# Destination one-hots for four edge tiles at a time from a row in PSUM, eight kept, and GpSimd's gather loop written out

## The diff under test

Three things are done. VectorE puts the numbers 0 to 255 once into PSUM bank 7, and the destinations are kept relative to the first node of their tile's (first) window, so that a one-hot no longer depends on the window. One operation then makes the one-hots of four tiles (or, in a group with border tiles, of two and two), into eight buffers in place of four. GpSimd's loop over the 160 tiles is written out in full: each gather reads its index straight from `src_index`, and the copies of indices, the wait for them and the `fence` increments are gone. A later `iota` on GpSimd and its conversion fall away, and some buffers move.

```diff
+        dst_in_pair = keep("dst_in_pair", [P, ET])
-        onehot_dst_r = at(X_AT + 12288, "onehot_dst_r", [P, 4, 2, P], F32R)
+        onehot_dst_r = at(X_AT + 12288, "onehot_dst_r", [P, 8, 2, P], F32R)
...
-            g.iota(iota_int3[:], pattern=[[1, NP]], base=0, channel_multiplier=0).then_inc(iota3_int, 1)
...
-            def gathers(j):
-                for r in range(2 * EPW):
-                    t = 2 * EPW * j + r
-                    need(g, edge_z_ready, t - 7)
-                    at_ = r % 16
-                    if r % 4 == 0:
-                        g.sem_inc(fence, 1)
-                        g.tensor_copy(gather_index[:, at_:at_ + 4], src_index[:, bass.ds(t, 4)]).then_inc(gather_index_ready, 1)
-                        need(g, gather_index_ready, 8 * j + r // 4 + 1)
-                    g.sem_inc(fence, 1)
-                    g.indirect_dma_start(gathered(r), None, x3_table[:, :],
-                                         bass.IndirectOffsetOnAxis(ap=gather_index[:, at_:at_ + 1], axis=0)).then_inc(
-                                             rows_gathered[r % 8], 16)
-                    if r % 4 == 0 and not (isinstance(j, int) and j == 0 and r < 4):
-                        attr_lo(4 * j + r // 8, (r // 4) % 2)
-            window_loop(g, gathers)
+            for t in range(ET):
+                need(g, edge_z_ready, t - 7)
+                g.indirect_dma_start(gathered(t), None, x3_table[:, :],
+                                     bass.IndirectOffsetOnAxis(ap=src_index[:, t:t + 1], axis=0)).then_inc(rows_gathered[t % 8], 16)
+                if t % 4 == 0 and t > 0:
+                    attr_lo(t // 8, (t // 4) % 2)
...
-            v.wait_ge(iota3_int, 1)
-            nc.vector.tensor_copy(iota_nodes[:], iota_int3[:]).then_inc(iota3_ready, 1)
+            nc.vector.tensor_copy(psum_bank[7][:, 0:2 * P], iota_nodes[:, 0:2 * P]).then_inc(pair_iota_ready, 1)
...
+            def dst_onehots(j, r):
+
+                t = 2 * EPW * j + r
+                need(v, message_summed, t - 4)
+                ahead = j + 1 if isinstance(j, int) and r == 2 * EPW else j if isinstance(j, int) else None
+                counts = [len(shifts(ahead, (r + i) % (2 * EPW))) for i in range(4)]
+                step = 4 if counts == [1] * 4 else 2
+                for i in range(0, 4, step):
+                    cols = counts[i] * P
+                    shape = [P, step, cols]
+                    nc.vector.tensor_tensor(onehot_dst_r[:, r % 8 + i:r % 8 + i + step].rearrange("p t a f -> p t (a f)")[:, :, 0:cols],
+                                            psum_bank[7][:, 0:cols].unsqueeze(1).to_broadcast(shape),
+                                            dst_in_pair[:, bass.ds(t + i, step)].unsqueeze(2).to_broadcast(shape), ALU.is_equal)
+
             def edges_lo(j):
                 for r in range(2 * EPW):
                     t = 2 * EPW * j + r
-                    need(v, message_summed, t - 3)
-                    ws = shifts(j, r)
-                    nc.vector.tensor_scalar(onehot_dst_r[:, r % 4, 0:len(ws)].rearrange("p a f -> p (a f)"),
-                                            iota_nodes[:, bass.ds((2 * j + ws[0]) * P, len(ws) * P)], dst_f32[:, bass.ds(t, 1)],
-                                            None, ALU.is_equal)
...
+                    if r % 4 == 3 and not (isinstance(j, int) and t + 1 >= ET):
+                        dst_onehots(j, r + 1)
...
+            dst_onehots(0, 0)
             window_loop(v, edges_lo)
```

More of the change, by code:

```diff
@@ L233, in build @@
         gate_weights = keep("gate_weights", [P, NT, NE])
-        gather_index = keep("gather_index", [P, 16], I32)
+        gather_index = keep("gather_index", [P, 1], I32)
         one_plus_eps = keep("one_plus_eps", [P, 2])
@@ L304, in build @@
         edge_attr_split = at(W_AT + NODE + 4096, "edge_attr_split", [P, 2, 2, D], F32R)
-        edge_z_row = at(X_AT, "edge_z_row", [P, D])
+        edge_z_row = at(X_AT + 4096 + 6144, "edge_z_row", [P, D])
         messages = at(X_AT + 4096, "messages", [P, 2, 2, D], F32R)
         message_whole = at(X_AT + 4096 + 4096, "message_whole", [P, D])
-        onehot_dst_r = at(X_AT + 12288, "onehot_dst_r", [P, 4, 2, P], F32R)
+        onehot_dst_r = at(X_AT + 12288, "onehot_dst_r", [P, 8, 2, P], F32R)
         w_edge_split = at(FREE + 8192, "w_edge_split", [P, 2, D], F32R)
@@ L314, in build @@
         x3_spill = nc.dram_tensor("x3_spill", [NT, P, D], F32)
-        iota_int3 = at(G_AT + 16384, "iota_int3", [P, NP], I32)
         bias1_gamma1 = at(XSP_AT, "bias1_gamma1", [P, 2, 2 * D])
@@ L319, in build @@
         vectors2_last = at(X_AT + 8192, "vectors2_last", [P, 3, D])
-        y1_or_m = at(X_AT, "y1_or_m", [P, 2 * D])
+        y1_or_m = at(X_AT + 16384, "y1_or_m", [P, 2 * D])
         y2_or_y = at(X_AT + 4096, "y2_or_y", [P, D])
-        x3_for_h0 = at(X_AT + 16384, "x3_for_h0", [P, D])
-        x3_plus_y2 = at(X_AT + 18432, "x3_plus_y2", [P, D])
+        x3_for_h0 = at(X_AT, "x3_for_h0", [P, D])
+        x3_plus_y2 = at(X_AT + 2048, "x3_plus_y2", [P, D])
         x3_for_residual = at(X_AT + 14336, "x3_for_residual", [P, D])
@@ L401, in build @@
         w_edge_loaded = sem("w_edge_loaded")
-        iota3_int = sem("iota3_int")
-        iota3_ready = sem("iota3_ready")
+        pair_iota_ready = sem("pair_iota_ready")
         table_rows_ready = sem("table_rows_ready")
@@ L598, in _ @@
             load_attr(3, 1)
-            sp.wait_ge(iota3_ready, 1)
             for i in range(4):
@@ L763, in _ @@
                         g.sem_inc(fence, 1)
-                        g.tensor_copy(gather_index[:, 0:1], src_index[:, bass.ds(t, 1)]).then_inc(gather_index_ready, 1)
-                        g.wait_ge(gather_index_ready, GEN_G + d * ET + t + 1)
+                        g.tensor_copy(gather_index[:], src_index[:, bass.ds(t, 1)]).then_inc(gather_index_ready, 1)
+                        g.wait_ge(gather_index_ready, d * ET + t + 1)
                         g.sem_inc(fence, 1)
                         g.indirect_dma_start(gathered_rows[:, 0], None, x3_table[:, :],
-                                             bass.IndirectOffsetOnAxis(ap=gather_index[:, 0:1], axis=0)).then_inc(rows_gathered[0], 16)
+                                             bass.IndirectOffsetOnAxis(ap=gather_index[:], axis=0)).then_inc(rows_gathered[0], 16)
                 g.wait_ge(edge_window_copied, GEN_W + NT)
@@ L1152, in violations @@
                 v.wait_ge(bounds_f32_ready, 1)
+                nc.vector.scalar_tensor_tensor(dst_in_pair[:], bounds_f32[:, 0, :], 0.0, dst_f32[:], ALU.max, ALU.subtract)
                 nc.vector.tensor_tensor(violation_flags[:, 0, :], dst_f32[:], bounds_f32[:, 0, :], ALU.is_lt)
@@ L1157, in violations @@
                 v.wait_ge(dve_setup, 5)
+                nc.vector.tensor_scalar(dst_in_pair[:], dst_in_pair[:], -1.0, None, ALU.mult)
                 nc.vector.tensor_reduce(violation_sums[:, 0:1], violation_flags[:], axis=AX.XY, op=ALU.add).then_inc(violations_ready, 1)
@@ L1517, in _ @@
             l2_norm(NT - 1, 1)
-            v.wait_ge(iota3_ready, 1)
+            v.wait_ge(pair_iota_ready, 1)
             v.wait_ge(x3_stored, 16 * NT)
@@ L1969, in scatter @@
                         if whole(r):
-                            last = nc.tensor.matmul(psum_bank[4 + w % 2], onehot_dst_r[:, r % 4, i].bitcast(F32),
+                            last = nc.tensor.matmul(psum_bank[4 + w % 2], onehot_dst_r[:, r % 8, i].bitcast(F32),
                                                     message_whole[:], start=first, stop=final)
                         else:
-                            nc.tensor.matmul(psum_bank[4 + w % 2], onehot_dst_r[:, r % 4, i], messages[:, r % 2, 0], start=first, stop=False)
-                            last = nc.tensor.matmul(psum_bank[4 + w % 2], onehot_dst_r[:, r % 4, i], messages[:, r % 2, 1], start=False,
+                            nc.tensor.matmul(psum_bank[4 + w % 2], onehot_dst_r[:, r % 8, i], messages[:, r % 2, 0], start=first, stop=False)
+                            last = nc.tensor.matmul(psum_bank[4 + w % 2], onehot_dst_r[:, r % 8, i], messages[:, r % 2, 1], start=False,
                                                     stop=final)
```

## The computation

```python
src, dst = (edge_index[0], edge_index[1])
edge_emb = edge_attr @ W_edge + b_edge                  # 20000 x 128 times 128 x 512
msg = jax.nn.relu(node_feats[src] + edge_emb)
aggr = jax.ops.segment_sum(msg, dst, num_segments=N)
h = (1.0 + eps) * node_feats + aggr
# then two linear layers with layer norm and gelu, a residual, and a two-layer MLP
```

## Baseline

| | before |
|---|---|
| median of three runs (lowest to highest) | 1594.35 us (1593.55 to 1594.88) |
| profiled execution: its own time, its span | 1597.49 us, 1595.8 us |
| busy in the span: TensorE, VectorE, ScalarE, GpSimd | 93%, 58%, 31%, 25% |
| stretch of the edge tiles, read from the trace | about 1030 to 1310 us of the span |
| granted TensorE clock over the span | 0.971 |

### Profiler output for the unedited kernel

One profiled execution on the slowest core, in us unless ns is written; L12 is line 12 of the kernel. 1 busy time (PEld: TensorE's weight loads), 2 busy tenths in 40 slices (PEclk: granted clock), 3 DMA queues, 4 the chain that ended last, 5 costly groups with the idle time before them and its releaser, 6 DMA issues.

```text
span 1595.8 us, 20268 instructions
## 1 busy us (share of the span) xinstructions
PE 1476.8 (93%) x6718; PEld 1153.8 (72%) x6718; DVE 927.9 (58%) x1561; ACT 499.6 (31%) x852; POOL 398.6 (25%) x570
## 2 busy tenths in 40 slices
PE   6989999999999999999999899498989878999995
PEld 4668887887887887878878688355555547878884
DVE  7666514343243333333355566589999975897554
ACT  7760312122122132222232211044544442332210
POOL 1001000100101010013001122477777752442111
PEclk9999799999999999999999999799999998999997
DMA  2010212122122121152531101377777753100111
GB/s 108 1 67 40 79 55 91 39 98 112 53 99 102 49 104 54 39 219 107 202 119 53 34 33 40 117 223 226 221 231 220 219 151 112 40 27 27 40 40 47
DMA packets 52367, 157.17 MB, mean 98 GB/s; under 512 B 7888, under 2 KB 8400, under 8 KB 49488
## 3 DMA queue, kind: packets, MB, share of 16 engines
q1 hardware_dynamic: 33104, 93.41, 17.0%
q0 software_dynamic: 19200, 62.93, 12.0%
HBM read 124.86 MB, written 31.46 MB: 98 GB/s over the span
## 4 chain that ended last, share of the span: by engine, by line
PE 67%; DVE 11%; issue 9%; POOL 8%; DMA 2%; ACT 2%; POOLq 0%; DVEq 0%; ACTq 0%; SPq 0%
PE banks L1849 13%; PE banks L1851 13%; PE banks L1850 13%; PE banks L1914 11%; POOL gathered L751 3%; PE banks L1801 3%; PE banks L1837 3%; POOL gathered_more L751 3%; PE banks L1947 3%; DMA gathered_more<-x_table,gather_index 2%; PE banks L1712 1%; PE banks L1818 1%; PE banks L1867 1%; DVE banks L1545 1%; PE banks L2041 1%
## 5 line engine op out<-in xcount | busy, mean ns | idle before, releaser
L1849 PE MATMUL banks<-w_first,x_agg_split 128*128 128x512 f32 x400 | 160.5, 401 | 4.5 <-DVE x_agg_split L1474 2.5
L1851 PE MATMUL banks<-w_first,x_agg_split 128*128 128x512 f32 x400 | 156.8, 392 | 0.0
L1850 PE MATMUL banks<-w_first,x_agg_split 128*128 128x512 f32 x400 | 156.6, 391 | 0.0
L698 POOL DMA_DIRECT2D g_spill<-g_out x40 | 21.9, 546 | 494.4 <-DVE r_out L1356 457.2
L1849 PE MATMUL banks<-w_hi,split 128*128 128x512 f32 x320 | 132.5, 414 | 11.0 <-DVE split L1586 5.9
L1849 PE MATMUL banks<-w_second,h_transposed 128*128 128x512 f32 x320 | 125.6, 393 | 7.0 <-DVE h_transposed L1345 7.0
L1851 PE MATMUL banks<-w_hi,split 128*128 128x512 f32 x320 | 127.9, 400 | 0.0
L1850 PE MATMUL banks<-w_lo,split 128*128 128x512 f32 x320 | 127.6, 399 | 0.0
L1851 PE MATMUL banks<-w_second,h_transposed 128*128 128x512 f32 x320 | 125.4, 392 | 0.0
L1850 PE MATMUL banks<-w_second,h_transposed 128*128 128x512 f32 x320 | 125.0, 391 | 0.0
L1351 DVE TENSOR_TENSOR h_nodes<-banks,bias_first 128x512 f32<-128x512 f32 x40 | 27.6, 691 | 143.5 <-PE banks L1851 135.2
(11 more groups left out here) (241 smaller groups left out, 3324.8 us busy)
## 6 DMA issues: line engine op xcount, KB each, us to landing
w_stage<-in_w_dram SPq DMA_DIRECT2D x8, 2048.0 KB, 8.0
g_spill<-g_out POOLq DMA_DIRECT2D x40, 256.0 KB, 2.3
r_spill<-r_out POOLq DMA_DIRECT2D x40, 256.0 KB, 2.6
g_raw<-g_spill SPq DMA_DIRECT2D x8, 1280.0 KB, 8.2
r_ring<-r_spill SPq DMA_DIRECT2D x40, 256.0 KB, 2.7
edge_attr_raw<-in_edge_attr_dram SPq DMA_DIRECT2D x40, 256.0 KB, 2.6
w_raw<-in_w_dram SPq DMA_DIRECT2D x32, 256.0 KB, 4.0
x_for_residual<-x_spill SPq DMA_DIRECT2D x20, 256.0 KB, 2.6
```

Of the source, the lines that this page charges most:

```text
L1849: nc.tensor.matmul(out, xh[:, c], wh[:, k, :], start=start and k == 0, stop=False)
L1850: nc.tensor.matmul(out, xh[:, c], wl[:, k, :], start=False, stop=False)
L1851: last = nc.tensor.matmul(out, xl[:, c], wh[:, k, :], start=False, stop=stop and k == KT - 1)
```

## Measured

Faster: a run takes 1.8% less time than it did.

The kernel after takes 1567.76 us (median; 1563.73 to 1571.08) against 1594.14 us before: ratio 0.9824, interval 0.9802 to 0.9845, so 1.8% faster. Its profiled execution took 1571.08 us, 26.4 us less than that of before.

The account below looks back on a forecast made before the run. VectorE and GpSimd were taken to bound the edge tiles, with GpSimd and TensorE setting the pace afterwards. Saving 0.68 us in each of 40 groups makes 27 us, from 1594 to 1567 us, range 1552 to 1580 us.

Parts of the forecast that it names:

- GpSimd's term: GpSimd, edge tiles: copy and wait, 0.98 us per four tiles, go; 0.30 us of issue returns; 27 us over 40 groups.
- two paces, 6.95 and 6.27 us: GpSimd's time for four edge tiles: 6.95 us before the change, 6.27 us forecast after it.
- VectorE's term: VectorE, edge tiles: one-hots fall from 2.15 to 0.89 us in four tiles, its work from 6.58 to about 5.3 us.
- Both engines had to be relieved together: Edge tiles: VectorE (26.33 of 27.8 us busy) and GpSimd (21.46 us, hardly waiting) are full at once, so both need relief.
- TensorE's 6.19 us in four tiles: TensorE, edge tiles: 6.19 us for four tiles sets the pace after the change, together with GpSimd's 6.27 us.
- The way to a slower kernel: TensorE's chain: one-hots and weight split standing bare make four tiles 7.57 us, the kernel 1619 us; chance of slower 0.03.

## Review

### Why the prediction was right

The main cause: a group of four edge tiles was paced by GpSimd, which spent 0.98 us in it on copying gather indices and waiting for its own copy. With that gone (and 0.30 us of issue back in its place) the group went from 6.88 to 6.20 us, 40 times, which is 27.2 us from the first gather to the last; the whole kernel went from 1594.14 to 1567.76 us. The gain came in full only because VectorE, 0.3 us behind GpSimd, got its room at the same time.

- GpSimd's term. Forecast: 0.98 us go, 0.30 us of issue come back, 0.68 us for each of 40 groups, 27 us, 1567 us. Measured: 6.88 - 6.20 = 0.68 us and 27.2 us. Its two paces, 6.95 and 6.27 us, were each 0.07 us too long, as they came from a stretch with slower groups in it; only their difference counted. A group took 6.88 us in the written-out part of the old loop as well, so the gain is that of the copy and its wait, not of writing the loop out. That the increments of `fence` might have been part of the 0.30 us was left open; the gap was 0.30 us without them, so they cost nothing there.
- VectorE's term. Forecast: the one-hots fall from 2.15 to 0.89 us in four tiles; measured 0.89 us. But VectorE's work was to fall from 6.58 to about 5.3 us in four tiles, and it fell to 22.70 / 4 = 5.68 us. The sum took whole record lengths off; the trace's records on VectorE overlap the next one by about 0.08 us, so ten operations less in 16 tiles saved some 0.2 us less for each four than their lengths say, and the rest of the 0.36 us was not traced. It cost the forecast nothing, since GpSimd's 6.20 us led.
- "Both engines had to be relieved together" was right for one side only. The new one-hots alone gained nothing (1596.04 against 1595.23 us, ratio 1.0005): GpSimd's group stayed at 6.88 us. The written-out loop alone gained 15.4 us (1579.87 us, ratio 0.9907), and there VectorE was busy 26.42 of 27.00 us. The change of the one-hots is worth the other 12 us (1579.87 to 1567.76 us), and only on top of the loop.
- What the prediction didn't ask is why a one-hot cost 0.52 us when the shortest took 0.27 us. It put the saving down to the new operation's length. The runs put it down to waiting between VectorE and GpSimd. With the written-out loop alone, 32 of 144 old one-hots (all data in SBUF) took over 0.6 us, and each of them ran into GpSimd's subtraction of 1.29 us (the low part of the edge attributes) and ended just behind it. Either half of the new one-hots ends that. With the row of node numbers in PSUM but one tile at a time, no one-hot took over 0.416 us, and the kernel took 1566.32 us (ratio 0.9821), as good as the whole change (0.9824). Four at a time with the row in SBUF missed the subtraction inside the loop, and VectorE's work was as small; but the kernel took 1576.35 us (0.9882), because 23 of 149 gathers of 0.95 us were stretched, by 8.4 us together. Of that, 3.4 us came from one-hots (gathers of up to 1.31 us) and 5.0 us from VectorE's split of the weights (up to 1.47 us), which stretched only 1 gather in the kernel after. So the row in PSUM is enough by itself; of the 8.6 us that it is worth against SBUF beside four at a time, 3.4 us are shown to be its own, and the rest hangs on when weight splits and gathers meet.
- The Trainium skill, page "SBUF — State Buffer", section "SBUF: two separate sides", says that VectorE and GpSimd share one port pair as "an exclusive lock, not a bandwidth split", taken by GpSimd's operations and by VectorE's in a two-port mode or, against a GpSimd operation that reads SBUF, with two SBUF inputs, and held by whichever starts first for the whole instruction. By that rule the old one-hot waits for the subtraction; the trace agrees: it ended 0.1 us behind it. Read plainly, a weight split that begins inside a gather would wait as well; the trace differs: all 24 of the kernel after began inside a gather and took 0.68 us, and none of those gathers was longer than 0.95 us. The Trainium skill, page "VectorE: DVE Perf Modes", section "Why PSUM operands drop a tier", says that a PSUM operand shuts out the two-port mode. By that rule a one-hot from PSUM would be slower but free of the lock; the run with the row in PSUM and one tile at a time agrees on both: none was held, and from 128 to 256 columns it went from 0.273 to 0.407 us at the shortest, where the old one from SBUF (a tensor against a scalar) went from 0.267 to 0.336 us, half as much for the same columns. At 128 columns, the width of most tiles, that cost next to nothing.
- TensorE's 6.19 us in four tiles was given as a pace beside GpSimd's. It was no fixed work: the same 89 matmuls of 16 tiles showed 24.75 us busy before and 23.15 us after, 5.8 us in four tiles. The error cost nothing here, since GpSimd's 6.20 us still led. With GpSimd relieved by another 0.56 us (half its subtraction left out, 0.74 in place of 1.30 us) the kernel took 1561.37 us (ratio 0.9789), a pace of 6.06 us in place of 5.64 us. Nine waits for ScalarE, 11.0 us, and 18 stretched gathers, 7.4 us, account for the difference, so the others stand close behind GpSimd; how close isn't settled.
- The way to a slower kernel, a block of one-hots and weight split standing bare in TensorE's chain (7.57 us for four tiles), didn't come about: the block stands ahead of the split in VectorE's order, not behind it, the group took 6.20 us, and the kernel with the one-hots spread, one for each tile, was no faster (1566.32 us).

### What to carry to other kernels

Where two engines are both near full, an edit to the one behind can measure as nothing and an edit to the one in front as part of the gain (here 0 and 15 of 26 us); read the work of each in the same stretch and change both before judging either. When the mean of a small operation is twice its shortest, look what runs on the other engine at the moment it ends: for VectorE beside GpSimd, moving one operand to PSUM ended the waits here, while making four at a time took them off VectorE and left GpSimd's gathers to wait. An index copy with a wait for itself, every four gathers, cost five times the copy, 0.98 us for 0.19 us, of which 0.68 us came back when it went.

### What the runs showed of the hardware that was not expected

The waiting goes both ways, and which side pays depends on who comes first. An old one-hot that ran into a subtraction ended 0.08 to 0.16 us behind it. In the run with the row in SBUF and four at a time, GpSimd's gather beginning at 1165.24 us, while VectorE's weight split (two operands in SBUF) ran from 1165.16 to 1165.85 us, took 1.43 us; the one at 1157.44 us, inside a one-hot that by its 0.68 us ended about 1157.91 us, took 1.29 us. In both the excess over 0.95 us (0.48 and 0.34 us) is what was left of VectorE's operation less 0.13 us; all 23 stretched gathers of that run fit this. A gather that had begun before VectorE's operation was not stretched: in the kernel after, the gather from 1159.51 us kept its 0.94 us although the weight split began at 1159.75 us. Nor did that weight split wait: it took 0.68 us, like the other 23 of the stretch. An old one-hot in that place did: in the run with the written-out loop alone, the one from 1157.00 us took 0.42 us in place of 0.27 us and ended at 1157.42 us, just behind a gather that ran from 1156.43 to 1157.38 us. So a meeting with a gather costs by the kind of VectorE's operation as well as by the order. With GpSimd's subtraction halved the phase shifted, and 18 of 152 gathers were stretched, by 7.4 us together and all by the weight split, which is part of why that run gained so little.
